# A transformer layer on eight cores: first sequence loaded ahead with rotated tokens first, and output transposes one tile later

### What does this kernel compute?

```python
# x: [16, 2048, 1024]; 16 heads of 64; hidden width 4096
q = (ln(x) @ wq + bq) ; k = ln(x) @ wk ; v = ln(x) @ wv + bv
q, k = apply_rope(q, k, cos, sin)        # only the last 1024 tokens are rotated, in bf16
attn = softmax(q @ k.T / sqrt(64)) @ v
x = x + ln(attn @ wo + bo)
h = bit_linear(x, w1)                    # act_quant per token, weight_quant to -1, 0, 1
h = silu(depthwise_conv1d(h, conv_w, conv_b))
x = x + ln(bit_linear(h, w2))
```

### Which lines change?

All 16 tiles of the first sequence get a place of their own, in memory that later buffers use (`xt1`, `vres1`, a `ptil` buffer), so that their loads no longer wait for one of three buffers. The tiles are taken in the order 8 to 15, 0 to 7, and the rotation of the first pair of heads runs two instructions a step from step 11. The tables of cosine and sine are made by GpSimd instead of VectorE, from four table loads instead of two. An Exp of one column stands on ScalarE ahead of the attention loop. The first load for the output phase is issued earlier in SyncE's order. In the output phase the transposes lag five tiles instead of four, and ScalarE copies the transposed tile out right after the first square root of its step. The feed-forward functions are not touched.

```diff
+FIRST_TILES = [(NT128 // 2 + i) % NT128 for i in range(NT128)]
-        for t in range(NT128):
+        for t in FIRST_TILES:
             self.pro.append(self.new("v", 0, t, "D"))
...
-    k.xt = [sb(es, f"xt{i}", [128, KC * T], BF16) for i in range(NSEQ)]
+    k.xt = [sb(es, "xt0", [128, KC * T], BF16)]
+    st = ExitStack()
+    k.xf = sb(st, "xf", [128, 8 * H])
+    st.close()
+    k.xt.append(sb(es, "xt1", [128, KC * T], BF16))
...
-    k.vres = [sb(st, f"vres{i}", [128, NKT * 512], BF16) for i in range(2)]
+    k.vres = [sb(st, "vres0", [128, NKT * 512], BF16)]
+    early = ExitStack()
+    k.xg = sb(early, "xg", [128, 4 * H])
+    early.close()
+    k.vres.append(sb(st, "vres1", [128, NKT * 512], BF16))
...
+    k.xe = sb(early, "xe", [128, H])
...
     q = k.sem
     n_small = 0
-    load_x(sy, k, 0)
-    load_x(sy, k, 1)
-    load_x(sy, k, 2)
+    for i in range(3):
+        load_first(sy, k, i, i + 1, k.xa[i], q["xa_ld"][i])
     for dst, src in ((k.stat[:, 48:48 + OC], k.bq), (k.wst[2][0:64, :], k.cos),
-                     (k.wst[0][0:64, :], k.sin),
+                     (k.wst[2][64:128, :], k.cos), (k.wst[0][0:64, :], k.sin),
+                     (k.wst[0][64:128, :], k.sin),
                      (k.wst[1][0:1, :], k.bo[None, :]), (k.convw_s[:], k.cw), (k.convb_s[:], k.cb)):
         sy.dma_start(dst, src).then_inc(q["small_ld"], 16)
         n_small += 16
     sy.dma_start(k.bvb[:], k.bv.partition_broadcast(128)).then_inc(q["bv_ld"], 16)
-    for t in range(3, NT128):
-        load_x(sy, k, t)
-    sy.wait_ge(q["const"], 2)
+    for n in range(7):
+        if n == 2:
+            sy.wait_ge(q["l1_var"], 1)
+        if n == 4:
+            sy.wait_ge(q["l1_var"], 3)
+        if n < 2:
+            dst = k.xg[:, n * 2 * H:(n + 1) * 2 * H]
+        elif n < 6:
+            dst = k.xf[:, (n - 2) * 2 * H:(n - 1) * 2 * H]
+        else:
+            dst = k.xe
+        load_first(sy, k, 3 + 2 * n, min(5 + 2 * n, NT128), dst, q["x2l_ld"][n])
+    sy.wait_ge(q["tables"], 1)
     load_x(sy, k, NT128)
     load_x(sy, k, NT128 + 1)
     pn = 0
@@ -404,6 +426,9 @@
                 t = NT128 + 4 * pi + LN_STEPS.index(i) + 2
                 if t < 2 * NT128:
                     load_x(sy, k, t)
+            if pi == NP2 - 1 and i == 6:
+                sy.wait_ge(q["pj_mm"], PLAN.find("v", 3, NKT - 1).fin)
+                load_at(sy, k, 0)
             while pn < len(PIECES) and PIECES[pn][:2] == (pi, i):
                 if pn == 0:
                     for n in range(3):
...
                 store_att(sy, k, pi * 4 + i // NKT - 1)
     store_piece(sy, k, pn - 1)
-    sy.wait_ge(q["pj_mm"], PLAN.find("v", 3, NKT - 1).fin)
-    load_at(sy, k, 0)
     store_att(sy, k, NP2 * 4 - 1)
 
 
+def load_first(sy, k, i0, i1, dst, done):
+
+    t0 = FIRST_TILES[i0]
+    if i1 == i0 + 1:
+        sy.dma_start(dst[:], k.x[0, t0 * 128:(t0 + 1) * 128, :]).then_inc(done, 16)
+    else:
+        for i in (i0, i0 + 1):
+            t = FIRST_TILES[i]
+            sy.dma_start(dst[:, (i - i0) * H:(i - i0 + 1) * H], k.x[0, t * 128:(t + 1) * 128, :]
+                         ).then_inc(done, 16)
+
+
+def x_tile(k, i):
+
+    if i < 3:
+        return k.xa[i][:]
+    if i < 7:
+        return k.xg[:, (i - 3) * H:(i - 2) * H]
+    if i < 15:
+        return k.xf[:, (i - 7) * H:(i - 6) * H]
+    return k.xe[:] if i == 15 else k.xa[i % 3][:]
+
+
+def x_loaded(v, k, i):
+    q = k.sem
+    if i < 3:
+        v.wait_ge(q["xa_ld"][i], 16)
+    elif i < NT128:
+        n = (i - 3) // 2
+        v.wait_ge(q["x2l_ld"][n], 32 if n < 6 else 16)
+    else:
+        v.wait_ge(q["xa_ld"][i % 3], 16 * (2 + (i - NT128) // 3))
+
+
 def load_x(sy, k, t):
     q = k.sem
-    if t >= 3:
-        u = t - 2
-        if u <= NT128:
-            sy.wait_ge(q["l1_appa"], u)
-        else:
-            sy.wait_ge(q["l1_appp"], u - NT128)
+    if t < NT128 + 3:
+        sy.wait_ge(q["l1_appa"], t % 3 + 1)
+    else:
...
@@ -478,6 +533,7 @@
            allow_small_or_imprecise_dtypes=True).then_inc(q["iota"], 1)
     load_wv(g, k, 0)
     load_wqk(g, k, 0)
+    pool_tables(g, k)
     g.wait_ge(q["l1_var"], 8)
     load_wqk(g, k, 1)
     pool_bound(g, k, o, 0)
@@ -499,6 +555,18 @@
                 g.dma_start(k.wo3[:], k.wo).then_inc(q["wo_ld"], 16)
             if i == 48 and pi + 1 < NP2:
                 pool_bound(g, k, o, pi + 1)
+
+
+def pool_tables(g, k):
+
+    q = k.sem
+    g.wait_ge(q["small_ld"], 8 * 16)
+    g.tensor_scalar(k.bq_pre[:], k.stat[:, 48:48 + OC], 0.125, None, op0=OP.mult)
+    g.tensor_copy(k.bo_row[:], k.wst[1][0:1, :])
+    g.tensor_copy(k.cosfm[:], k.wst[2][:])
+    g.wait_ge(q["const"], 1)
+    ins = g.tensor_scalar(k.sinfm[:], k.wst[0][:], k.stat[:, 16:17], None, op0=OP.mult)
+    ins.then_inc(q["tables"], 1)
 
 
 def load_wqk(g, k, pi):
...
+            while pro and not (t < NT128 and pro[0].kind == "v" and pro[0].b == FIRST_TILES[t]):
                 g = pro.pop(0)
...
 
 
-def vector_tables(v, k):
-
-    q = k.sem
-    v.wait_ge(q["small_ld"], 6 * 16)
-    v.tensor_scalar(k.bq_pre[:], k.stat[:, 48:48 + OC], 0.125, None, op0=OP.mult)
-    v.tensor_copy(k.bo_row[:], k.wst[1][0:1, :])
-    for h in (0, 64):
-        v.tensor_copy(k.cosfm[h:h + 64, :], k.wst[2][0:64, :])
-        v.tensor_scalar(k.sinfm[h:h + 32, :], k.wst[0][0:32, :], -1.0, None, op0=OP.mult)
-        ins = v.tensor_copy(k.sinfm[h + 32:h + 64, :], k.wst[0][32:64, :])
-    ins.then_inc(q["const"], 1)
-
-
 def vector_attention(v, k, o):
     q = k.sem
     v.wait_ge(q["iota"], 2)
@@ -873,6 +928,7 @@
     v.memset(k.c1sb[:], 0.0)
     v.memset(k.s2s[:], 0.0)
     for r in range(4):
+        v.memset(k.stat[r * 32:(r + 1) * 32, 16:17], -1.0 if r % 2 == 0 else 1.0)
         c = (r % 2) * 64
         v.memset(k.pick[r * 32:(r + 1) * 32, c:c + 64], 1.0 / 32.0)
@@ -888,9 +944,13 @@
             ln_shift1(v, k, t - 1)
         if t >= 3:
             take_out(v, k, o, pro[t - 3])
-        if t == 2:
-            vector_tables(v, k)
-    for _ in rope(v, k, o, 0):
+        if t == 11:
+            v.wait_ge(q["tables"], 1)
+            turning = rope(v, k, o, 0)
+        if t >= 11:
+            for _ in range(2):
+                next(turning, None)
+    for _ in turning:
         pass
     squares(v, k, o, 0)
     take_out(v, k, o, PLAN.find("n", 0, 0))
...
@@ -962,7 +1022,8 @@
             u = t - 2
             XT = k.xt[0][:].rearrange("p (c n) -> p c n", n=T)
             a.wait_ge(q["l1_tp"], u + 1)
-            a.copy(XT[:, :, u * 128:(u + 1) * 128],
+            w = FIRST_TILES[u]
+            a.copy(XT[:, :, w * 128:(w + 1) * 128],
                    k.sc[u % 2][:].rearrange("p (c n) -> p c n", n=128)).then_inc(q["l1_ev"], 1)
         if 1 <= t <= NT128:
             u = t - 1
@@ -970,20 +1031,21 @@
             a.wait_ge(q["l1_mb"], u + 1)
             if u >= 2:
                 a.wait_ge(q["l1_tp"], u - 1)
-            a.activation(k.ln1b[u % 2][:], k.xa[u % 3][:], AF.Identity,
+            a.activation(k.ln1b[u % 2][:], x_tile(k, u), AF.Identity,
                          scale=k.stat[:, so + 2:so + 3], bias=k.stat[:, so + 3:so + 4]
                          ).then_inc(q["l1_appa"], 1)
         if t >= 6 and t % 4 == 2:
             for kind in ("q", "k"):
-                g = PLAN.find(kind, 0, t // 4 - 1)
+                g = PLAN.find(kind, 0, FIRST_TILES[t - 6] // 4)
                 a.wait_ge(q["pj_mm"], g.fin)
                 cols = slice(g.b * 512, (g.b + 1) * 512)
                 if kind == "q":
-                    a.wait_ge(q["const"], 2)
+                    a.wait_ge(q["tables"], 1)
                     a.activation(k.qres[0][:, cols], k.pj[g.n % 2][:], AF.Identity, scale=0.125,
                                  bias=k.bq_pre[:, 0:1]).then_inc(q["ev_a"], 1)
                 else:
                     a.copy(k.kres[0][:, cols], k.pj[g.n % 2][:]).then_inc(q["ev_a"], 1)
+    a.activation(k.stat[:, 60:61], k.epst[:], AF.Exp)
     for G in range(NP2 * NSTEP):
         pi = G // NSTEP
         if G % NSTEP == 0:
@@ -1079,8 +1141,9 @@
 def tensor_wo(te, k):
     q = k.sem
     te.wait_ge(q["wo_ld"], 16)
+    te.wait_ge(q["tables"], 1)
     te.wait_ge(q["ex"], NP2 * NSTEP)
-    for t in range(NW + 4):
+    for t in range(NW + 5):
         if t == 2:
             te.wait_ge(q["acc_cp"], NP2 * 4)
             te.wait_ge(q["l_cp"], NP2 * 4)
@@ -1103,7 +1166,7 @@
                                k.ones_row[0:1, 0:128], k.bo_row[0:1, hh * 512:(hh + 1) * 512],
                                start=False, stop=True)
             mm.then_inc(q["wo_mm"], 1)
-        i = t - 4
+        i = t - 5
         if i >= 0:
             te.wait_ge(q["w_rnd"], i + 1)
             if i == 0:
@@ -1176,11 +1239,18 @@
 
 def scalar_wo(a, k):
     q = k.sem
-    for t in range(NW + 4):
+    for t in range(NW + 5):
         if t < NW:
             a.wait_ge(q["w_var3"], t + 1)
             a.activation(k.std3[:, t:t + 1], k.mv3[:, 2 * t + 1:2 * t + 2], AF.Sqrt,
```

(40 more changed lines are left out.)

### What did one profiled run look like?

The page is one execution under the profiler, slowest core; times in us unless marked ns, Lnnn a source line. Parts: engine busy times, 40 slices in busy tenths (PEclk is TensorE's granted clock), DMA queues, the critical chain, the costliest instruction groups (busy, mean ns, idle before and its releaser), DMA issues.

```text
span 2563.3 us, 47627 instructions; the slowest of 8 cores (2551.9 to 2563.3 us)
## 1 busy us (share of the span) xinstructions
PE 2313.2 (90%) x16116; PEld 879.9 (34%) x16116; DVE 1355.0 (53%) x2423; ACT 1571.5 (61%) x1637; POOL 514.4 (20%) x524
## 2 busy tenths in 40 slices
PE   3699999999999999999868887999999997999998
PEld 1222222222222222222223333444444443444443
DVE  4566666555554444334426764666667754444431
ACT  3488888898889998989984553333323433334331
POOL 0011111223233223332104557000000001122121
PEclk9899999999999999999999888999999998999999
DMA  5423232446443222332017565111333354454441
GB/s 133 119 83 98 89 91 73 130 123 168 139 138 91 69 79 77 80 88 74 16 30 232 184 219 170 71 67 68 98 99 112 108 172 160 132 162 138 142 148 66
DMA packets 130542, 290.66 MB, mean 113 GB/s; under 512 B 11265, under 2 KB 60545, under 8 KB 129666
## 3 DMA queue, kind: packets, MB, share of 16 engines
q1 hardware_dynamic: 122594, 254.98, 31.1%
q0 software_dynamic: 7712, 32.64, 5.9%
HBM read 211.10 MB, written 92.34 MB: 118 GB/s over the span
## 4 chain that ended last, share of the span: by engine, by line
PE 76%; DVE 9%; ACT 6%; issue 5%; DMA 3%; DVEq 0%; SPq 0%; POOL 0%; ACTq 0%; POOLq 0%
PE pwx L1324 17%; PE p L1579 16%; PE sc L640 10%; PE pj L598 9%; PE acc L658 8%; PE psum L672 5%; PE pj L607 4%; ACT ptil L994 3%; PE pw L1097 3%; PE pcx L1345 2%; ACT qx L1207 1%; DVE vres L769 1%; DVE bnbuf L1143 1%; DMA xt<-hs_sp 1%; DVE bnbuf L1144 1%
## 5 line engine op out<-in xcount | busy, mean ns | idle before, releaser
L994 ACT ACTIVATE ptil<-sc,negM 128x1024 bf16<-128x1024 f32 x1024 | 1079.2, 1113 | 136.7 <-PE sc L642 130.8
L1324 PE MATMUL pwx<-xt,wq 128*128 128x512 bf16 x2048 | 456.9, 382 | 5.1 <-DVE hsc L1424 3.6
L1579 PE MATMUL p<-wq,xt 128*128 128x512 bf16 x2048 | 448.4, 382 | 0.5 <-issue 0.5
L640 PE MATMUL sc<-qres,kres 64*128 64x512 bf16 x1024 | 398.9, 390 | 26.6 <-ACT ptil L994 25.1
L642 PE MATMUL sc<-qres,kres 64*128 64x512 bf16 x1024 | 400.4, 391 | 0.0
L1484 ACT ACTIVATE hsb<-pcx,convb_s 128x512 bf16<-128x512 f32 x256 | 155.1, 688 | 323.6 <-PE pcx L1345 323.6
L598 PE MATMUL pj<-xt,wqk_s 128*128 128x512 bf16 x1024 | 279.8, 384 | 17.4 <-DVE qres L756 6.0
L1579 PEld LDWEIGHTS p<-wq,xt 128*128 128x128 bf16 x2048 | 201.3, 98 | 244.4 <-issue 7.7
L658 PE MATMUL acc<-ptil,vres 128*64 128x512 bf16 x1024 | 275.5, 392 | 8.9 <-DVE accs L907 7.4
L1324 PEld LDWEIGHTS pwx<-xt,wq 128*128 128x128 bf16 x2048 | 196.3, 98 | 248.3 <-issue 23.6
L660 PE MATMUL acc<-ptil,vres 128*64 128x512 bf16 x1024 | 275.8, 393 | 0.0
(11 more groups left out here) (165 smaller groups left out, 2389.3 us busy)
## 6 DMA issues: line engine op xcount, KB each, us to landing
wst<-w1l SPq DMA_DIRECT2D x64, 512.0 KB, 3.7
wst<-w2l SPq DMA_DIRECT2D x64, 512.0 KB, 4.5
hs_sp<-hsb SPq DMA_DIRECT2D x128, 256.0 KB, 2.7
xt<-hs_sp SPq DMA_DIRECT2D x32, 1024.0 KB, 12.6
xa<-x SPq DMA_DIRECT2D x32, 512.0 KB, 4.3
xrb<-x SPq DMA_DIRECT2D x32, 512.0 KB, 9.2
x_sp<-x2t SPq DMA_DIRECT2D x32, 512.0 KB, 5.7
x2r<-x_sp SPq DMA_DIRECT2D x32, 512.0 KB, 4.1
```

What stands on the lines that cost most here:

```text
L640: te.matmul(sc[:, 0:512], KK[0:64, kt * 128:(kt + 1) * 128], Q[0:64, qc * 512:(qc + 1) * 512], start=True, stop=True, tile_position=(0, 0))
L994: a.activation(k.ptil[G % NP][:], k.sc[G % 2][:], AF.Exp, bias=k.negM[:, pi:pi + 1], scale=1.0).then_inc(q["ex"], 1)
L1324: mm = te.matmul(k.pwx[b % 3][:], k.wq[:, place + kc * 128:place + (kc + 1) * 128], k.xt[s][:, kc * T + j * 512:kc * T + (j + 1) * 512], s ...
L1579: mm = te.matmul(k.p2[n % 3][:, hh * 512:(hh + 1) * 512], k.xt[idx % 2][:, base:base + 128], k.wq[:, place + hh * 512:place + (hh + 1) * 512],
```

### What were the times without the change?

| what | value |
|---|---|
| time, median of 3 runs | 2567.26 us (2566.12 to 2567.59) |
| time of the profiled execution | 2565.25 us |
| its span, slowest core (of 2551.9 to 2563.3) | 2563.3 us |
| TensorE matmul busy | 2313.2 us (90%) |
| ScalarE busy | 1571.5 us (61%) |
| VectorE busy | 1355.0 us (53%) |
| GpSimd busy | 514.4 us (20%) |
| chain that ended last | PE 76%, DVE 9%, ACT 6%, issue 5%, DMA 3% |
| mean granted TensorE clock, by core | 0.971 to 0.975 |

### What did the forecast say?

Load traffic was to bound the prologue, TensorE and VectorE together the output phase. Savings of 29 + 5.5 + 33 - 2 = 65 us gave 2502 us, range 2484 to 2526 us in 8 cases of 10.

### Did it help?

The kernel now needs 2.4% less time.

The changed kernel takes 2507.01 us (median of 4 runs, 2506.0 to 2507.55) against 2567.39 us before (4 runs): 60.4 us less, a ratio of 0.9764 with a 95% interval of 0.9747 to 0.978. Some executions of a kernel show a lower granted clock on the cores of one die and take 80 us or more longer; all times here leave them out.

A forecast was written before the change was run, and what follows sets the result against it.

The forecast's parts named there:

- Output phase: Output phase: one more tile of lag makes ScalarE's quantized tile ready; step about 5.2 us, 1.2 us a tile over 28 tiles, 33 us.
- The end of the phase: End of the output phase: the extra step from the longer lag costs about 2 us.
- Prologue: Before the first scores: traffic limits, x in by about 68 us, first scores near 92 us; saves about 29 us.
- Turn to the output phase: Start of output phase: TensorE's 5.61 us wait for the first load of attention results goes by earlier issue; 5.5 us saved.
- The forecast's 201 GB/s: Prologue: traffic rate of the 10 to 20 us window, by which x and weights take some 57 us.
- The way to slower: Early loads delay first projections, residual loads limit the output phase, clock falls below 0.89: 2575 us; slower by over 0.2%: 0.02.

### Why was the prediction right in sum, and wrong in the prologue?

The forecast was 2502 us with a range of 2484 to 2526; 2507.01 us was measured. The main cause of the 60.4 us is that TensorE no longer waits, in the output phase, for the tile that ScalarE quantizes as the last operation of its step. That phase alone, put into the kernel before, brought 43.1 us. That the sum came so close is in part luck: 20 us too much in the prologue were balanced by 11 us too little in the output phase and by smaller terms.

- **Output phase: mechanism right, term too small.** The forecast gave 33 us, 1.2 us a tile. First to last projection fell by 43.8 us, from 198.2 to 154.4. The step of the forecast was 5.2 us, taken from TensorE's busy time before the change. That busy time was itself inflated by the waits: a tile's 16 projection matmuls took 4.9 to 5.3 us behind eleven of fourteen waits of 1.9 us or more and 3.6 us otherwise. The mean of one was 428 ns and is 386 ns now, and 379 ns with this part of the change alone. The granted clock of the stretch, a mix of the levels of 1.2 and 2.4 GHz, was 0.89 and is 0.97. So the wait cost its own length and slow matmuls after it, and VectorE's round of 4.83 us became the limit. By the Trainium skill, "TensorE: Matmul & The Clock Gate", section "What's actually happening", an idle TensorE is put down to 1.2 GHz from 2.4; the trace agrees, the clock rose as the waits went.
- **Which half of it.** The forecast spoke of the lag alone. With the lag of five and ScalarE's copy left late the phase takes 166.9 us, with the early copy and a lag of four 188.7 us. The lag is worth 31.3 to 34.3 us and the order of ScalarE's step 9.5 to 12.5: behind the scaled copy of the projection, the copy of the transposed tile kept the only transpose buffer from TensorE for 0.7 us a tile, against 0.4 us now.
- **The end of the phase.** An extra step was to cost 2 us; the drain grew by 0.4 us.
- **Prologue: the step that failed.** The forecast took the loads as the limit. It had x in by 68 us, put four more tiles of about 4 us each behind that, so the last tile out at 84 us, and had the first scores near 92 us, 29 us saved. They came at 113.5 us, 9.0 us saved. The loads were in when forecast (326 to 344 GB/s from 30 to 60 us, and the last load ends at 66.3 us), and the pace was nearly right: VectorE takes the projected V of the first tile out at 40.3 us and that of the last at 105.3 us (medians of 8 cores), 4.4 us a tile, and the 8.2 us from there to the first scores are those of the forecast too. What failed is the overlap. The engines did not keep up with the loads: at 68 us six tiles were through, so that ten were still to come and not four. The loop starts late, since nothing but three tiles of x can go before 37 us, where the fourth tile lands behind weights, tables and a broadcast bias; from there it goes at its own pace. With thirteen of the loads left out altogether V is taken out from 36.0 to 99.5 us, 4.2 us a tile, and the first scores still came at 107.3 us. TensorE's idle time before the transposes of the prologue, ended by ScalarE's normalized tile, was 23.0 us and is 22.6 us.
- **Hidden rotation and early loads, apart.** Run after the loop, the rotation stands 8.3 us in the open, but the first scores come only 3.7 us later than with it hidden: hidden, it delays the last V by 2.2 us, and behind the loop VectorE then waits 3.0 us for the last copy of K. Loads through three buffers cost 4.2 us. Waits for x of 5.6, 3.6 and 5.1 us stood in the chain before, 14.3 us in all, yet from the first V to the last the loop took 68.3 us before and takes 65.6 us now: once the waits were gone, the engines' chain took most of their place. The two parts are 7.9 of the 9.0 us; the remaining 1.1 us, with the tables made on GpSimd, was not run apart, and is less than the cores of one run differ (112.7 to 115.3 us).
- **Loads in the burst.** The Trainium skill, in "HBM Reference", section "Specifications (TRN2)", puts a core's share at about 358 GB/s when both cores of a pair stream. The 326 to 344 GB/s here, at a DMA share of about 1, come near it. The forecast's 201 GB/s was the rate of a window with weights and small tables in it; before 30 us the changed kernel has the same rate, 184 and 201 GB/s, and so the loads ended about when forecast.
- **Turn to the output phase.** 5.5 us were forecast for TensorE's wait for the first load of attention results. That wait is gone, but the gap between the last scores and the first output projection shrank by 3.4 us, from 7.5 to 4.1 us. The forecast took the wait of the slowest core, 5.61 us, where the gap was 9.1 us; over the cores it was 6.9 to 9.3 us.
- **Between first and last scores** 3.0 us went that the forecast placed elsewhere or not at all. About 1.3 us is the load of the Exp table, which now stands ahead of the first scores (its 1.28 us stood between the first scores and their exponential); where the other 1.7 us went is open.
- **The way to slower came in its first part only.** The forecast's worst case was that the early loads crowd out the first weights, and that the loads of residual tiles then limit the output phase. Beside the burst of loads TensorE's granted clock from 30 to 60 us is 0.83 on the slowest core, where it was 1.00 on that of the kernel before, and the first V comes 2 us later than before; without the thirteen loads it comes 4.2 us earlier than with them. In the output phase the DMA share rose from 0.64 to 0.86 at 272 GB/s, and no wait for a residual tile stands in the steady part; one of 10.4 us stands in the chain at its start, as before the change (10.5 us).

### What carries over to other kernels?

When an engine waits for what another engine makes last in its step, one more step of lag can take the wait out, and the buffers behind it are best freed early in the step; here the lag was worth 31 to 34 us and the order 9.5 to 12.5. The busy time of a TensorE that stands now and then is not its floor: here its projections took up to 5.3 us right after a wait and 3.6 us otherwise. Before loads are moved ahead, count how many tiles the engines can have finished when the last load lands, from when the first can start and at their own pace: here six of sixteen, and the ten others set the time. A wait for a load in the chain promises at most what that pace leaves.

### What did the runs show of the hardware?

The Exp table was loaded in front of the first exponential of the kernel before. The timeline of ScalarE there, before the change:

```profile
121.67 1.28 ACT L994 ACT_TABLE_LOAD   x1 [12.53 <-PE sc L642]
122.96 4.13 ACT L994 ACTIVATE ptil<-sc,negM 128x1024 bf16<-128x1024 f32 x4
```

The load takes 1.28 us and the exponential starts at its end. The Trainium skill, in "ScalarE: Activation LUTs", section "What ACT_TABLE_LOAD costs", gives about 1283 ns for the load and some 1380 ns for a drain beside it; the trace agrees with the first, and nothing of a drain's length stands between the two here.

Another surprise is a small operation. At the end of the first sequence VectorE multiplies two tiles of 128x16 and takes 2.05 us for it, more than for a maximum over 128x1024 (1.22 us); for the second sequence the same operation takes 0.18 us. Timeline of the kernel after:

```profile
1423.24 2.05 DVE L1230 TENSOR_TENSOR rst<-rst,tqn 128x16 f32<-128x16 f32 x1
```

The next transposes waited 3.15 us for ScalarE right behind it, and the projection after them took 6.07 us, the slowest of this stretch. Why the first multiplication is slow was not tried; it takes 2.05 us in the kernel before as well.
